# Expert rows gathered over all eight batches, and softmax sums on eight rows of 64

**Profiler page.** How to read it: one execution, slowest core, us unless ns; L and a number is a source line. 1 busy time by engine, 2 the same in 40 slices (tenths; PEclk the granted TensorE clock), 3 DMA queues, 4 the chain that set the end, 5 groups by cost and what they waited for, 6 DMA issues and landing times. The chain is left out here.

```text
span 861.8 us, 16877 instructions
## 1 busy us (share of the span) xinstructions
PE 715.9 (83%) x5095; PEld 627.2 (73%) x5095; DVE 684.2 (79%) x1295; ACT 457.3 (53%) x1183; POOL 487.8 (57%) x418
## 2 busy tenths in 40 slices
PE   1711369999999997688898897988999999999993
PEld 1700158999999996567776776876888887888873
DVE  5189968757667665499999999999889888898895
ACT  1502133444444442566676665665677676776761
POOL 1100075555555550588889788787566565665651
PEclk9855589999999999899999999999999999999998
DMA  6200077999999994022222232222121111111112
GB/s 220 79 0 0 0 225 241 282 300 282 295 290 292 302 286 150 25 74 67 58 87 64 66 92 56 73 72 69 50 57 38 45 55 43 43 49 43 52 40 61
DMA packets 59854, 99.65 MB, mean 116 GB/s; under 512 B 9472, under 2 KB 35072, under 8 KB 59680
## 3 DMA queue, kind: packets, MB, share of 16 engines
q1 hardware_dynamic: 39344, 56.51, 21.0%
q0 software_dynamic: 9216, 25.18, 10.7%
q10 hardware_dynamic: 11248, 17.41, 5.4%
HBM read 77.96 MB, written 21.10 MB: 115 GB/s over the span
## 5 line engine op out<-in xcount | busy, mean ns | idle before, releaser
L761 POOL DMA_INDIRECT x_in<-xn_rows,token_of x128 | 123.9, 968 | 169.4 <-POOLq L240 80.7
L1397 POOL TENSOR_TENSOR pair_lo<-pair_f,pair_hi 128x512 fp32r<-128x512 f32 x64 | 91.0, 1421 | 81.7 <-ACT pair_hi L1241 81.2
L1211 ACT ACTIVATE w_f<-ps_s 128x1024 f32<-128x1024 f32 x64 | 65.8, 1028 | 80.7 <-PE ps_s L1071 80.7
L1381 POOL DMA_INDIRECT sh_raw<-slot_y,slots x64 | 88.8, 1388 | 33.0 <-POOLq L602 21.7
L820 DVE TENSOR_TENSOR he<-ps_gu,gate_e 64x256 f32<-64x256 f32 x128 | 54.7, 427 | 65.9 <-ACT gate_e L739 64.9
L1344 DVE TENSOR_TENSOR ot_lo<-ot_f,ot_hi 128x512 fp32r<-128x512 f32 x64 | 97.2, 1518 | 1.4 <-ACT ot_hi L1235 1.4
L1392 POOL TENSOR_TENSOR pair_f<-w_f 128x512 f32<-128x512 f32 x64 | 83.0, 1298 | 13.8 <-ACT w_f L1211 12.3
L1410 POOL TENSOR_TENSOR q_scale<-q_var,minus_half 128x4 f32<-128x4 f32 x64 | 73.1, 1143 | 28.4 <-DVE q_var L1356 27.2
L1337 DVE TENSOR_TENSOR w_lo<-w_f,w_hi 128x1024 fp32r<-128x1024 f32 x64 | 84.2, 1316 | 1.7 <-ACT w_hi L1219 1.5
L1069 PE MATMUL ps_q<-wa_hi,xs_hi 128*128 128x256 f32 x256 | 78.4, 306 | 0.0
L1174 PE MATMUL ps_acc<-wa_hi,ot_hi 128*128 128x256 f32 x256 | 71.4, 279 | 3.1 <-DVE ot_lo L1344 3.1
(11 more groups left out here) (221 smaller groups left out, 2264.7 us busy)
## 6 DMA issues: line engine op xcount, KB each, us to landing
we<-w_expert SPq DMA_DIRECT2D x128, 192.0 KB
slot_y<-y_out ACTq DMA_DIRECT2D x64, 256.0 KB, 4.7
rec_b<-rec_line SPq DMA_DIRECT2D x64, 256.0 KB, 3.3
wa_raw<-w_attn SPq DMA_DIRECT2D x16, 272.0 KB, 4.8
x_sb<-x SPq DMA_DIRECT2D x8, 256.0 KB, 5.6
xn_rows<-x_sb SPq DMA_DIRECT2D x2, 1024.0 KB, 4.8
x_in<-xn_rows,token_of POOLq DMA_INDIRECT x128
x_back<-x SPq DMA_DIRECT2D x8, 256.0 KB, 3.7
```

Source lines behind the costliest of these rows:

```text
L761: nc.gpsimd.indirect_dma_start(x_in[:, i, k, :], None, xn_rows, bass.IndirectOffsetOnAxis(token_of[:, 2 * d + k:2 * d + k + 1], 0)).then_i ...
L1381: nc.gpsimd.indirect_dma_start(picks[:, i, k, :], None, slot_y, bass.IndirectOffsetOnAxis(slots[:, at, k:k + 1], 0)).then_inc(picked_in[i] ...
L1397: nc.gpsimd.tensor_tensor(pair_lo[:, :], pair_f[:, :], pair_hi[:, :].bitcast(F32), ALU.subtract).then_inc(pair_lo_ready, 1)
```

**Timings so far.**

- time, median of 3 runs: 861.73 us
- profiled execution: time, span: 863.67 us, 861.8 us
- TensorE (PE) busy: 715.9 us, 83% of the span
- VectorE (DVE) busy: 684.2 us, 79%
- GpSimd (POOL) busy: 487.8 us, 57%
- ScalarE (ACT) busy: 457.3 us, 53%

**Task.**

```python
xn = _layernorm(x)
# attention on layernorm(xn) * g_norm: q of 16 heads, one k and one v for all heads
q = l2norm(xa @ Wq) * 4;  k = l2norm(xa @ Wk) * 4;  v = xa @ Wv
attn = softmax(einsum('bhid,bjd->bhij', q, k))
s = layernorm(concat_heads(attn @ v) @ Wout) * g_out
# mixture: the four best experts of each token, weighted, and the shared ones
ffn = sum over the 4 chosen of score * expert(xn)  +  shared(xn)
out = x + s * silu(ffn)
```

**Change tried.** Four things, one diff. The gathers and their sums are spread over all eight batches: each tile now takes four units, with one gather (issued after q_scale, at the end of GpSimd's step) and one sum a unit, and the semaphore of a pair of gathers becomes one for each gather. The tanh and the gate of a tile, which stood in every second step, stand in two steps of eight. The row sums of a unit's 512 columns are laid on 8 rows of 64 and no longer on 4 of 128: 16 matmuls of 64 columns in place of 8 of 128, the reciprocal works on 8x64, and the line in HBM is written from 8 rows. Five batches share one loop (`Fori(2, B)`), where there were two loops with a batch written out between them.

```diff
         QT = 2 * TT
-        pick_f = sbuf(attention, "pick_f", [P, QT, QT])
-        pick_row = sbuf(attention, "pick_row", [P, QT, QT], F32R)
+        ROWS, ROW = 8, PAIR // 8
+        pick_f = sbuf(attention, "pick_f", [P, ROWS, ROWS])
+        pick_row = sbuf(attention, "pick_row", [P, ROWS, ROWS], F32R)
...
-        rec_rows = sbuf(work, "rec_rows", [QT, 2, P])
+        rec_rows = sbuf(work, "rec_rows", [ROWS, 2, ROW])
...
-        sum_rows = ps_sum[0:QT, 0:P]
+        sum_rows = ps_sum[0:ROWS, 0:ROW]
...
         def steps(eng, step):
             for b in range(2):
                 for hp in range(HP):
-                    step(b, hp, True)
-            with eng.Fori(2, MIXED) as b:
+                    step(b, hp)
+            with eng.Fori(2, B) as b:
                 for hp in range(HP):
-                    step(b, hp, True)
-            for hp in range(HP):
-                step(MIXED, hp, True)
-            with eng.Fori(MIXED + 1, B) as b:
-                for hp in range(HP):
-                    step(b, hp, False)
+                    step(b, hp)
             for hp in range(LATE):
-                step(B, hp, False)
+                step(B, hp)
...
-        def tile_at(b, hp, back):
-            return some(TOPK * b + hp // 2 - back, 1)
+        def tile_of(b, hp, lag):
+            return TT * b + (hp - lag) // TOPK
+
+        def tile_rows(at):
+            return shared_y[:, some(at, 1), :].rearrange("p t d -> p (t d)")
...
 # TensorE, in step
-                        for c in range(QT):
+                        for c in range(ROWS):
                             for w in (pair_hi, pair_lo):
-                                last = nc.tensor.matmul(sum_rows, pick_row[:, c, :], w[:, c * P:(c + 1) * P],
-                                                        start=(c == 0 and w is pair_hi), stop=(c == QT - 1 and w is pair_lo))
+                                last = nc.tensor.matmul(sum_rows, pick_row[:, c, :], w[:, c * ROW:(c + 1) * ROW],
+                                                        start=(c == 0 and w is pair_hi), stop=(c == ROWS - 1 and w is pair_lo))
...
 # ScalarE, in step
-                    if mix and hp % 2 == 0 and mixed(b, hp, 4):
-                        i = (hp // 2) % 2
-                        act.wait_ge(sum_step, TOPK * (TOPK * b + hp // 2 - 1))
-                        if mixed(b, hp, 8):
-                            act.wait_ge(gate_kept, TOPK * b + hp // 2 - 3)
+                    if hp in (2, 6) and live(b, hp, 6):
+                        at, i = tile_of(b, hp, 6), ((hp - 6) // TOPK) % 2
+                        act.wait_ge(sum_step, TOPK * (at + 1))
+                        if live(b, hp, 14):
+                            act.wait_ge(gate_kept, at - 1)
                         nc.scalar.activation(tanh[:, i, :], total[:, i, :], ACT.Tanh, scale=0.5).then_inc(tanh_done, 1)
...
 # VectorE, combine (called at the head of step)
-                    if mixed(b, hp, 2):
-                        j = 1 - i
-                        dve.wait_ge(picked_in[j][half], 32 * (2 * b + (hp // 2 + 1) // 2))
-                        dve.wait_ge(gates_now, at)
-                        for k in range(2 * half, 2 * half + 2):
-                            if k:
-                                dve.wait_ge(sum_step, TOPK * (at - 1) + k)
-                            base = shared_y[:, tile_at(b, hp, 1), :].rearrange("p t d -> p (t d)") if k == 0 else total[:, j, :]
-                            nc.vector.scalar_tensor_tensor(total[:, j, :], picks[:, j, k, :], gate_now[:, j, k:k + 1], base,
-                                                           ALU.mult, ALU.add).then_inc(sum_step, 1)
+                    if live(b, hp, 2):
+                        at, i, k = tile_of(b, hp, 2), ((hp - 2) // TOPK) % 2, (hp - 2) % TOPK
+                        dve.wait_ge(picked_in[i][k], 16 * (b + 1 if hp >= 2 else b))
+                        dve.wait_ge(gates_now, at + 1)
+                        if k:
+                            dve.wait_ge(sum_step, TOPK * at + k)
+                        nc.vector.scalar_tensor_tensor(total[:, i, :], picks[:, i, k, :], gate_now[:, i, k:k + 1], total[:, i, :] if k else tile_rows(at),
+                                                       ALU.mult, ALU.add).then_inc(sum_step, 1)
...
 # GpSimd
-                def fetch(b, hp, n):
-
-                    i, half, at = (hp // 2) % 2, hp % 2, TOPK * b + hp // 2
-                    if mixed(b, hp, 4):
-                        pool.wait_ge(sum_step, TOPK * (at - 1))
-                    k = 2 * half + n
+                def fetch(b, hp):
+
+                    at, i, k = tile_of(b, hp, 0), (hp // TOPK) % 2, hp % TOPK
+                    if at >= 2:
+                        pool.wait_ge(sum_step, TOPK * (at - 2) + k + 1)
                     nc.gpsimd.indirect_dma_start(picks[:, i, k, :], None, slot_y,
-                                                 bass.IndirectOffsetOnAxis(slots[:, at, k:k + 1], 0)).then_inc(picked_in[i][half], 16)
+                                                 bass.IndirectOffsetOnAxis(slots[:, at, k:k + 1], 0)).then_inc(picked_in[i][k], 16)
...
-                    if mixed(b, hp, 0):
-                        fetch(b, hp, 0)
                     if live(b, hp, 2):
                         pool.wait_ge(pair_hi_ready, u - 1)
                         nc.gpsimd.tensor_tensor(pair_lo[:, :], pair_f[:, :], pair_hi[:, :].bitcast(F32), ALU.subtract).then_inc(pair_lo_ready, 1)
...
                     if started(b):
                         pool.wait_ge(qsum_ready, u + 1)
                         nc.gpsimd.tensor_tensor(q_scale[:, :], q_var[:, :], minus_half[:, 0:4], ALU.pow).then_inc(qscale_ready, 1)
-                    if mixed(b, hp, 0):
-                        fetch(b, hp, 1)
+                    if started(b):
+                        fetch(b, hp)
```

More of the change, by code:

```diff
@@ L887, in build @@
         gates_now = sem("gates_now")
-        picked_in = [[sem(f"picked_in{i}{h}") for h in range(2)] for i in range(2)]
+        picked_in = [[sem(f"picked_in{i}{k}") for k in range(TOPK)] for i in range(2)]
         sum_step = sem("sum_step")
@@ L942, in build @@
         ps_acc = psum(work_ps, "ps_acc", [P, TT, D])
-        sum_rows = ps_sum[0:QT, 0:P]
+        sum_rows = ps_sum[0:ROWS, 0:ROW]
         ps_kv = ps_sum[:, :].rearrange("p (t n) -> p t n", t=TT)
-        assert HP // 2 == TOPK and B == 2 * TOPK
-        MIXED = B // 2
+        assert HP == TT * TOPK
         UNITS_A = B * HP
@@ L973, in live @@
             return 0 <= HP * b + hp - lag < UNITS_A
-        def mixed(b, hp, lag):
-            return not isinstance(b, int) or 0 <= HP * b + hp - lag < MIXED * HP
         def started(b):
@@ L1045, in _, with step @@
             def _(sp):
-                def step(b, hp, mix):
+                def step(b, hp):
                     u = HP * b + hp
@@ L1058, in step @@
                         sp.wait_ge(rec_ready, u - 2)
-                        sp.dma_start(rec_line[i].rearrange("(c n) -> c n", c=QT), rec_rows[:, i, :]).then_inc(rec_stored[i], 16)
+                        sp.dma_start(rec_line[i].rearrange("(c n) -> c n", c=ROWS), rec_rows[:, i, :]).then_inc(rec_stored[i], 16)
                         sp.wait_ge(rec_stored[i], 16 * (HP // 2 * b + (hp - 1) // 2))
@@ L1273, in combine @@
                 def combine(dve, b, hp):
[L1275 to L1282, removed]
@@ L1294, in step @@
-                def step(b, hp, mix):
+                    if hp % TOPK == 0 and live(b, hp, 0):
+                        at = tile_of(b, hp, 0)
+                        nc.vector.tensor_copy(gate_now[:, (hp // TOPK) % 2, :].unsqueeze(1), gates[:, some(at, 1), :]).then_inc(gates_now, 1)
+                    if hp in (3, 7) and live(b, hp, 7):
+                        at, i = tile_of(b, hp, 7), ((hp - 7) // TOPK) % 2
+                        dve.wait_ge(tanh_done, at + 1)
+                        nc.vector.scalar_tensor_tensor(tile_rows(at), tanh[:, i, :], 1.0, total[:, i, :], ALU.add, ALU.mult).then_inc(gate_kept, 1)
@@ L1302, in step @@
                         last.then_inc(xs_ready, 1)
-                    if mix:
-                        combine(dve, b, hp)
+                    combine(dve, b, hp)
                     if hp in (1, 3) and (not isinstance(b, int) or b >= 2):
@@ L1309, in step @@
                         dve.wait_ge(out_normed, b)
-                        if mix:
-                            dve.wait_ge(gate_kept, TT * (b - 2) + i + 1)
+                        dve.wait_ge(gate_kept, TT * (b - 2) + i + 1)
                         finish(dve, some(TT * (b - 2) + i, 1), i, TT * (b - 2) + i + 1)
@@ L1428, in _ @@
                 dve.wait_ge(x_again, 16 * B)
+                dve.wait_ge(gate_kept, TILES)
                 for i in range(TT):
```

**Forecast.** The prediction took VectorE's two sums ahead of q_norm to bound units with gathers, and TensorE the others. 861.7 us less 27 from the slow units plus 12 for the softmax sums gave 847 us, range 835 to 861.

**After the run.** Faster: a run takes 3.8% less time than it did.

The changed kernel took 829.32 us (median of 4 runs, 825.52 to 832.21) against 861.95 us before (859.1 to 863.65): ratio 0.9622, 95% interval 0.9573 to 0.9671, a gain of 32.6 us. The forecast was 847 us, range 835 to 861.

What follows compares the result with a forecast made beforehand.

Steps and rivals of the forecast that it cites:

- About 32 units run slower than the others and give back some 27 us: Attention units with gathers, 8.0 us or more against 7.27 without: about 32 give back some 0.85 us each, 27 us.
- Sixteen matmuls of 64 columns cost some 12 us: Softmax sums on TensorE: a third to a half of the 31 us that an unhalved step would cost over 64 units.
- Two sums ahead of q_norm overfill VectorE's hole: Units with gathers: two VectorE sums of about 0.5 us delay q_norm; TensorE waits about 1.05 us each time.
- Without gathers TensorE sets the pace, at 7.2 to 7.3 us: Attention units without gathers: TensorE sets the pace, 7.27 us each, while VectorE idles ahead of q_norm, waiting for q_scale.
- The reciprocal gives margin rather than time: VectorE's 0.94 us reciprocal has half the elements a row; some 0.4 us a unit goes, as margin rather than time.
- The one gather after q_scale falls into time in which GpSimd waited for pair_hi: GpSimd's step in every unit: its one gather, after q_scale, fits in time in which it waited for pair_hi.

**Why the prediction was wrong.**

The main cause of the measured gain of 32.6 us: in the first 32 units GpSimd had a second gather in each unit, between its operations pair_f and pair_lo, in a chain (q_scale, gather, pair_f, gather, pair_lo, and by way of VectorE's ot_lo, the low part of the attention's output, and q_var back to q_scale), and the change takes it out. Shown: with that gather left out of the old kernel, and all sums kept, the first 32 units took 242.2 us and not 260.7; with a small GpSimd operation of about the same length in its place, 261.2. The ordinary units (third and fourth of a batch of 8, from the second batch on) took 7.7 to 7.8 us with the gather, 6.7 to 7.0 without it, and 7.6 to 7.8 with the other operation in its place. So 18.5 us are shown of the 33.1 that the first 32 units gained in the traces; in the changed kernel they take 227.6 us.

- **"About 32 units run slower than the others and give back some 27 us."** Right in kind, short in size: 33.1 us, 1.03 us a unit where 0.85 was taken, read from rough counts of units in 80 us. That it came near with the wrong main cause is in part luck: the figure was the difference of two paces, and the change halves the gathers of these units together with the sums.
- **"Sixteen matmuls of 64 columns cost some 12 us."** This is the step that failed, and some 11 of the 18 us between forecast and result. The term was put at a third to a half of the cost of an unchanged step; in the trace the step halved. They start 0.03 us apart where the eight of 128 columns started 0.06 apart, and take 0.50 us of a unit where those took 0.48: some 1.3 us over 64 units, an estimate from these two, and not 12. The Trainium skill, TensorE: Matmul & The Clock Gate, section Back-to-back issue gap, gives up to 64 columns a floor of about 25 ns a matmul in isolation at 2.4 GHz, an estimate of 0.4 us for sixteen. The measured step, 31 ns at a granted clock of 1.00, lies above that floor and near it.
- **"Two sums ahead of q_norm overfill VectorE's hole."** This reading, that VectorE's sums of the gathered rows make q_norm late and TensorE wait, is wrong as the main cause. The wait for q_norm was read rightly as the symptom, but with every second sum left out of the old kernel the first 32 units took 264.6 us, no less than the 260.7 before, and the ordinary units stayed at 7.7 to 7.8. VectorE was 94% busy there, and part of that was operations standing beside GpSimd: ot_lo took 2.19 us next to pair_lo, 0.67 us at its shortest. It holds in some units near the end of a batch: with the gather left out, the second sum of the third batch's fifth unit ran into pair_f, took 1.98 us and not 0.48, and TensorE waited 2.1 us for q_norm behind it. The Trainium skill, SBUF — State Buffer, section Who interferes with whom, says that a tensor_tensor with both inputs in SBUF contends with GpSimd's reads, and that the order of issue decides who blocks. The trace agrees with the contention; on who gives way it doesn't by the recorded starts, in which ot_lo began 0.34 us ahead of pair_lo and was still the one that grew (recorded spans of GpSimd are rough).
- **What is left, 14.6 us of the first half (242.2 to 227.6).** Halving the sums and the gate work together with the gather, with the row sums still on 4 rows, gave 230.0 us. So some 12 us go with the sums once the gather is gone, though alone they bring nothing. By place, 13.8 of the 14.6 us lie in the fifth, seventh and eighth units of the batches, and in the fifth the second sum is seen to hold up q_norm; the seventh and eighth were not followed. The 12 us are read across two kernels that differ in the sums, in how often the gate is made and in the loops; no run halved only the sums after the gather, so they are inferred.
- **"Without gathers TensorE sets the pace, at 7.2 to 7.3 us."** Only in part. With the row sums on 8 rows alone the last 31 units took 212.4 us where 220.1 was the time before, so VectorE's longer reciprocal had a say. The first five units of a batch kept their 6.6 to 7.1 us; the last three went from 7.3, 9.2 and 7.7 us to 6.8, 8.2 and 7.0, and there TensorE did not set the pace. The changed kernel's second half, 221.0 us, is nearly the old one by accident: the 8 rows gave 7.7 us and the gathers and sums that moved in took 8.6.
- **"The reciprocal gives margin rather than time."** Nearly right. In the changed kernel, where gathers and sums are spread, it is worth about 5 us (with the row sums put back on 4 rows it took 834.62 us, against 829.32; 0.9694 and 0.9622 of before, with intervals that overlap at their ends; by the traces 4.6 us over 63 units). Alone in the old kernel it was worth nothing (862.79 us, ratio 0.9998), since 6 us lost in the first half met 7.7 gained in the second.
- **"The one gather after q_scale falls into time in which GpSimd waited for pair_hi."** Right for one: in the changed kernel a unit goes from q_scale to q_scale in 6.67 us with 4.96 us of GpSimd's work, and pair_lo waits 0.79 us for ScalarE's pair_hi. It doesn't hold for two: with both gathers put there in the old kernel the first 32 units took 278.1 us.

**What to carry to other kernels.**

Follow the order on each engine around one whole unit and add up the loop before blaming the engine with the highest busy share: here a chain through GpSimd, busy for 83% of the slow half, set the pace of most units, and VectorE's 94% was in part standing beside it. Do it for more than one unit: near the end of a batch another engine held the loop. A cost that leaves an engine brings time only if nothing on that engine grows in its place; the saved 0.40 us of the reciprocal turned into a longer w_lo at once. Work for an in-order helper engine that comes in a burst is worth spreading until each unit's loop lies under the pace of the main engine.

**What the runs showed that was not expected.**

- A gather's issue on GpSimd took 0.94 to 1.06 us in most units where none of VectorE's subtractions ran beside it (up to 1.28 us where a sum was running as it began), 1.77 us when it began 0.65 us into w_lo, and 3.12 us when w_lo, qt_lo and ot_lo ran through it; it then ended 0.20 us after ot_lo. The Trainium skill, SBUF — State Buffer, section Who interferes with whom, infers that a tensor_tensor does not stall DMA descriptor generation; these durations do not bear that out.
- TensorE's granted clock fell after long waits in the units. With the row sums on 8 rows alone TensorE was busy for 6.17 of 10 us, and the mean granted clock was 0.91 in that stretch and 0.68 in the next 8 us, between the two levels of 2.4 and 1.2 GHz (columns: length, then busy time of PE, PEld, DVE, ACT and POOL, clock, DMA share, GB/s):

```profile
540.00:550.00 10.00, 6.17 (x50) 4.98 (x48) 9.40 (x16) 3.38 (x11) 5.89 (x6) 0.91 0.18 53
550.00:558.00 8.00, 8.00 (x52) 7.49 (x51) 4.19 (x10) 4.28 (x14) 3.53 (x4) 0.68 0.21 66
```

The kernel before had one such stretch (0.83 from 585 to 595 us), the changed one none in its units. What the clock alone is worth was not measured.
